# A ring of ten state tiles, an adjacency ring of six slots, and row blocks loaded ahead of most constants

## The chip, the cores and the metric

The kernel runs on one core of a Trainium2 chip. The metric is the device time of one execution in microseconds (us). Three runs of the kernel before gave 2374.92, 2378.16 and 2378.90 us, median 2378.16 us. One further execution was recorded by the hardware profiler; all trace rows below come from it.

## What is computed

`x` is [4096, 256], `adj` is [4096, 4096], all f32.

```python
x = x + relu(a_norm @ layernorm(x) @ W.T + b)       # a_norm = D^-1/2 (adj + I) D^-1/2
x = x + ffn(layernorm(x))
# ffn: h = x @ W_fc1.T + b_fc1                      (4096 x 512)
#      u, z = split(h @ W_in.T)                     (1024 channels each)
#      u = silu(causal conv of 4 taps along the 4096 rows)
#      dt, B, C = split(u @ W_xproj.T);  delta = softplus(dt @ W_dt.T + b_dt)
#      h_t = exp(delta_t * A) * h_(t-1) + (delta_t * u_t) * B_t   16 states per channel, a scan over 4096 rows
#      y = sum over the states of h * C, + u * D;  out = (y * silu(z)) @ W_out.T @ W_fc2.T + b_fc2
```

The recurrence is 1024 channels x 16 states over 4096 rows.

## The kernel before, in words

**Setup.** All 4096 rows are passed once in 32 blocks of 128. For each block SyncE (SP) loads the block's 128x4096 row block of `adj` (`rows`, 2 MB, two buffers, L365), its `x` (L367) and two slices of the transposed adjacency (L369, four buffers). VectorE (DVE) sums the row block (L1192) and does the layernorm statistics (L1195 to L1202), GpSimd (POOL) takes two powers (L466, L467), TensorE (PE) transposes the normalised block (L895), multiplies it by the GNN weight (L901), folds a piece of W_in with W_fc1 (L907) and adds the block's share to the adjacency products of the first 1024 output rows (L882). Before block 4 and later SP waits for `adj0_free`, which PE gives after the products of the block four back; the next row block is queued on SP behind that wait.

Ahead of the loop, SP issues all constants in one list, CONSTS and then PADDED (L357, L360): `winT` (4 MB) first, 1.5 MB of others behind it. PE and DVE both wait until all have landed (`const_landed`, CONST_ALL). PE then makes 128 products of `winT` with the bias `bfc1` (L867) and four groups that open banks (L915); DVE makes `amat`, `fold` and 32 small `taps_w` tiles (L1174 to L1184) ahead of its loop. `taps_w` is first read by PE long after the loop.

**Main part.** The 4096 rows are eight chunks of 512. A chunk is 128 units, x = 0 to 127: two groups of 16 states, and for each state (a step) G = 4 tiles of 128 channels x 512 rows. For each unit ScalarE (ACT) makes the decay `exp(delta*A)` (L711, two PSUM banks), POOL the drive `du*B` (L504, four tiles), and DVE runs the scan (L1263) into `hbuf` and, five units late (ADD_LAG), an add (L1273) of C times a transposed tile into `yT`. PE transposes the four state tiles of a finished step block by block (`turn_h`, L1027): the transposition of unit n needs the whole step scanned, and the add of unit n-2 done (two banks, T_BANKS). ACT copies the last column of the step's four tiles to `state` one step later (`save_state`, L717), for the next chunk.

`hbuf` is two sets of four tiles, chosen by `s % 2`. The scan of a step's first tile (q == 0) waits until all four transpositions of the step two back are done (`t_full`) and its ends are saved (`saved`).

```python
if q == 0:
    if unit or not first:
        dve.wait_ge(t_full, k * UNITS + (g * NS + s) * TB)
    dve.wait_ge(saved, (k + 1) * (NG * NS) + g * NS + s - 1)
```

Everything else is placed by hand at unit numbers, in lists at the head of the file (Y_AT, IN_AT, CONV_AT, DBC_AT, GNN_AT and so on), on each engine's own program order: input projections, conv, gates, output products, and the 64 adjacency products of the chunk two ahead (`gnn_product`, L934, at GNN_AT). For these SP loads a 128x256 adjacency tile (L384) and its 128x256 right side from a scratch tensor (L386) into a ring of ADJ_SLOTS = 8, at ADJ_AT: load v stands six units behind the place of product v-8 and waits for it (`adj_free`). On SP the same order holds the loads of B (`bcast`, L391) and of the conv taps (L406).

Of the kernel before, what the change touches and what calls it, by code (L numbers as in the profile page):

```python
# [8 lines left out]
ACT = mybir.ActivationFunctionType  # L9
ALU = mybir.AluOpType  # L10
AX_X = mybir.AxisListType.X

P = 128
N = 4096
C = 256
DM = 512
DI = 1024
NS = 16
R = 32
T = 512  # L20
NCH = N // T
TB = T // P
CT = DI // P
G = 4
NG = CT // G
# [3 lines left out]
EPS = 1e-5  # L29
HALF = T // 2  # L30
NV = 2 * NJ
ADJ_SLOTS = 8
SETUP_SLOTS = 4
DEC_SLOTS = 2
DRV_SLOTS = 4
B_SLOTS = 4
A_BANKS = 2
D_BANKS = 1
T_BANKS = 2
TAPS = 4  # L40
E = R + 2 * NS
CG = P // TAPS


class Tally:
# [17 lines left out]
    def leave(self, times):  # L63
# [4 lines left out]
UNITS = NG * NS * G  # L68
# [20 lines left out]
GNN_AT = [3, 4, 5, 7, 7, 11, 11, 13, 19, 19, 25, 28, 28, 29, 31, 33, 33, 34, 36, 38, 39, 39, 41, 43, 43, 44, 46, 48, 49, 49, 51, 52,  # L89
          58, 58, 59, 61, 62, 64, 64, 66, 66, 69, 71, 72, 73, 73, 75, 75, 76, 81, 81, 82, 83, 100, 103, 104, 106, 107, 109, 109, 112,  # L90
          113, 114, 115]
# [22 lines left out]
STORE_OUT_AT = 31  # L114
OWN_AT = 12
TAPS_AT = [max(IN_AT[i] + 12, CONV_AT[i - 1] + 5 if i else 0) for i in range(CT)]
ADJ_AT = [4, 4, 4, 6, 6, 8, 8, 8] + [x + 6 for x in GNN_AT[:NV - ADJ_SLOTS]]


def a_uses(last):  # L120
# [64 lines left out]
def build(nc, t):  # L185
    nc.disable_value_cache = True
    ctx = ExitStack()
    with ctx:
        def sb(name, *shape):
            return ctx.enter_context(nc.sbuf_tensor(name, [P, *shape], F32))  # L190

        def sem(name):
            return ctx.enter_context(nc.semaphore(name))
# [11 lines left out]
        taps_w = sb("taps_w", CT, TAPS, CG)  # L205
        ident = sb("ident", P)
        bin_c = sb("bin_c", 2 * CT)
        convw = sb("convw", CT, TAPS)
# [4 lines left out]
        amat = sb("amat", CT, NS)  # L213
# [2 lines left out]
        mhalf = sb("mhalf", TB)  # L216
        dinv = sb("dinv", NJ)

        adj_r = sb("adj_r", ADJ_SLOTS, HALF)
        adj0 = adj_r[:].rearrange("p (b u) t -> p b (u t)", b=SETUP_SLOTS)  # L220
        xin = sb("xin", TB, C)
        xwi = sb("xwi", TB, C)
        x1 = sb("x1", TB, C)
# [12 lines left out]
        state = sb("state", NS, CT)  # L236
        yT = sb("yT", NG, TB, G * P)
        big = sb("big", 14336)
        u = big[:, 0:4096].rearrange("p (i t) -> p i t", t=T)
        hbuf = big[:, 4096:8192].rearrange("p (b q t) -> p b q t", b=2, t=T)  # L240
        zs = big[:, 8192:10240].rearrange("p (q t) -> p q t", t=T)
        du = big[:, 10240:14336].rearrange("p (i t) -> p i t", t=T)
        big2 = sb("big2", 8192)
        delta = big2[:, 0:4096].rearrange("p (i t) -> p i t", t=T)
        xw_r = big2[:, 4096:6144].rearrange("p (b c) -> p b c", c=C)
        drive = big2[:, 6144:8192].rearrange("p (b t) -> p b t", t=T)

        winT = big[:, 0:8192].rearrange("p (m e) -> p m e", m=KT)
        woutM = big[:, 8192:12288].rearrange("p (m d) -> p m d", m=KT)
# [3 lines left out]
        bfc1 = xo[:, 0, FT, 0:KT]  # L253
# [7 lines left out]
        fold = ud[:, 0:CG]  # L261
# [4 lines left out]
        def bank(name):  # L266
# [6 lines left out]
        bank_g01 = [[bank_g, decay[DEC_SLOTS - 1]], bank_t]  # L273


        const_landed = sem("const_landed")
        late_landed = sem("late_landed")
        pool_const = sem("pool_const")
# [52 lines left out]

        block = ctx.enter_context(nc.Block())

        CONSTS = [
            (winT, t["winT"].rearrange("(m p) e -> p m e", p=P)),
            (wfc1, t["wfc1"].rearrange("(m p) f -> p m f", p=P)),
            (bfc1, t["bfc1"]),
            (gnn_w, t["gnn_w"].rearrange("(f p) o -> p f o", p=P)),
            (convw[:], t["conv_w"]), (convw_c[:], t["conv_wc"]), (convb[:], t["conv_b"]), (bdt[:], t["b_dt"]), (dpar[:], t["D"]),
            (amat[:], t["A_log"]),  # L340
# [12 lines left out]
        @block.sync  # L353
        def _(sp):
            sp.sem_inc(out_stored, 32)
            for dst, src in CONSTS:
                sp.dma_start(dst, src).then_inc(const_landed, 16)  # L357
            sp.wait_ge(pool_const, 4)
            for dst, src in PADDED:
                sp.dma_start(dst, src).then_inc(const_landed, 16)  # L360
            with sp.Fori(0, NJ // SETUP_SLOTS) as jp:
                for b in range(SETUP_SLOTS):
                    j = jp * SETUP_SLOTS + b
# [15 lines left out]

            def load_adj(c, v):  # L380
                h, j = v // NJ, v % NJ
                s = v % ADJ_SLOTS
                sp.wait_ge(adj_free, (c - 2) * NV + v + 1)
                sp.dma_start(adj_r[:, s, :],  # L384
                             t["adjT"][j * P:(j + 1) * P, bass.ds(c * T + h * HALF, HALF)]).then_inc(adj_landed[s], 16)
                sp.dma_start(xw_r[:, s, :], xw_dram[j * P:(j + 1) * P, :]).then_inc(adj_landed[s], 16)  # L386
# [153 lines left out]
        def _(act):  # L540
# [12 lines left out]
            for b in range(SETUP_SLOTS):  # L553
                act.sem_inc(xw_stored[b], 16)

            act.wait_ge(const_landed, CONST_ALL)
            nc.scalar.activation(amat[:], amat[:], ACT.Exp).then_inc(act_const, 1)
            nc.scalar.activation(convb[:], convb[:], ACT.Copy, scale=0.5)
# [155 lines left out]
            def save_state(k, g, s):  # L714

                act.wait_ge(scanned, k * UNITS + (g * NS + s + 1) * G + SCAN_FREE)
                nc.scalar.activation(state[:, s, g * G:(g + 1) * G], hbuf[:, s % 2, :, T - 1],  # L717
                                     ACT.Copy).then_inc(saved, 1)

            def beside(k, x, first, last, pre):  # L720

# [120 lines left out]
        def _(pe):  # L842
# [15 lines left out]
            pe.sem_inc(t_full, TB)  # L858
            pe.sem_inc(adj_free, ADJ_SLOTS)
            pe.sem_inc(adj0_free, SETUP_SLOTS)  # L860
            pe.wait_ge(const_landed, CONST_ALL)
            pe.wait_ge(pool_const, 6)

            dst = fill_a()
            for c in range(2 * CT):
                for m in range(KT):
                    mm = nc.tensor.matmul(dst[:, c:c + 1], winT[:, m, c * P:(c + 1) * P], bfc1[:, m:m + 1],  # L867
                                          start=(m == 0), stop=(m == KT - 1))
            mm.then_inc(a_full, 1)
            def fold_out(i):  # L870
                dst = fill_a()
                for m in range(KT):
                    mm = nc.tensor.matmul(dst[:, 0:C], woutM[:, m, i * P:(i + 1) * P], wfc2T[:, m, :],
                                          start=(m == 0), stop=(m == KT - 1))
                mm.then_inc(a_full, 1)
# [49 lines left out]
            def gnn_product(k, v):  # L925

                h, j = v // NJ, v % NJ
                s = v % ADJ_SLOTS
                pe.wait_ge(adj_landed[s], ((k - 2) * (NV // ADJ_SLOTS) + v // ADJ_SLOTS + 1) * 32)
                if j == 0:  # L930
                    pe.wait_ge(g_taken, 2 * k + h)
                for b in range(2):

                    mm = nc.tensor.matmul(bank_g[:, b * C:(b + 1) * C], adj_r[:, s, b * P:(b + 1) * P], xw_r[:, s, :],  # L934
                                          start=(j == 0 and b == 0), stop=False, skip_group_check=True)
                mm.then_inc(adj_free, 1)
                if j == NJ - 1:
                    own_product(k, h, bank_g).then_inc(g_full, 1)
# [81 lines left out]
            def turn_h(k, g, s, b, first):  # L1020
                n = (g * NS + s) * TB + b
                if b == 0:
                    pe.wait_ge(scanned, k * UNITS + (g * NS + s + 1) * G + SCAN_FREE)
                if n >= T_BANKS or not first:
                    pe.wait_ge(t_free, k * UNITS + n - T_BANKS + 1)
                for q in range(G):
                    mm = nc.tensor.transpose(bank_t[b % T_BANKS][:, q * P:(q + 1) * P], hbuf[:, s % 2, q, b * P:(b + 1) * P], ident[:])  # L1027
                mm.then_inc(t_full, 1)

            def turn_y(k, g, b):  # L1030
# [131 lines left out]
        def _(dve):  # L1162
# [7 lines left out]
            dve.sem_inc(d_free, D_BANKS)  # L1170
            dve.sem_inc(scanned, SCAN_FREE)
            dve.sem_inc(rows_free, 2)
            dve.wait_ge(act_const, 1)
            nc.vector.tensor_scalar(amat[:], amat[:], -1.0, None, ALU.mult).then_inc(dve_const, 1)  # L1174
            dve.wait_ge(const_landed, CONST_ALL)
            dve.wait_ge(pool_const, 6)
            nc.vector.tensor_tensor(fold, ident[:, 0:CG], ident[:, CG:2 * CG], ALU.add).then_inc(dve_const, 1)
            for c in range(2, TAPS):
                dve.wait_ge(dve_const, c)
                nc.vector.tensor_tensor(fold, fold, ident[:, c * CG:(c + 1) * CG], ALU.add).then_inc(dve_const, 1)  # L1180
            dve.wait_ge(dve_const, TAPS)
            for i in range(CT):
                for c in range(TAPS):
                    nc.vector.tensor_scalar(taps_w[:, i, c, :], fold, convw[:, i, c:c + 1], None, ALU.mult).then_inc(dve_const, 1)  # L1184

            me.per = 2 * SETUP_SLOTS
            with dve.Fori(0, NJ // SETUP_SLOTS) as jp:
                me.enter(jp)
                for b in range(SETUP_SLOTS):
# [12 lines left out]
                    nc.vector.tensor_scalar(xj[:, b, :], xj[:, b, :], mv[:, b, 0:1], srstd[:, b:b + 1],  # L1202
                                            ALU.subtract, ALU.mult).then_inc(xn_ready, 1)
                me.leave(NJ // SETUP_SLOTS)
            me.per = 3 * TB

            def x1_part(k, h, part, first=False):
# [46 lines left out]

            def scan(k, g, s, q, first):
                unit = (g * NS + s) * G + q
                if q == 0:
                    if unit or not first:
                        dve.wait_ge(t_full, k * UNITS + (g * NS + s) * TB)
                    dve.wait_ge(saved, (k + 1) * (NG * NS) + g * NS + s - 1)  # L1260
                dve.wait_ge(decay_ready, k * UNITS + unit + 1)
                dve.wait_ge(drive_ready, k * UNITS + unit + 1 + DRIVE_FREE)  # L1262
                nc.vector.tensor_tensor_scan(hbuf[:, s % 2, q, :], decay[unit % DEC_SLOTS][:], drive[:, unit % DRV_SLOTS, :],  # L1263
                                             state[:, s, g * G + q:g * G + q + 1], ALU.mult, ALU.add).then_inc(scanned, 1)

            def add_up(k, n, started):
# [139 lines left out]
```

## Time and profile before

| what | value |
|---|---|
| runs | 2374.92, 2378.16, 2378.90 us (median 2378.16) |
| the profiled execution | 2374.14 us |
| its span in the trace | 2372.3 us |
| setup loop on DVE | 25.0 to 260.1 us |
| first scan, last scan start | 337.5, 2345.0 us |
| scans, adds | 1024 each |

The profiled execution's own time is 1.8 us more than its span, and 4.0 us less than the median of the runs. The times in the trace are us from the start of the span. A line such as "[1.09 <-PE bank_t L1027]" says that the engine sat idle 1.09 us before this instruction, until line 1027 on PE released it.

### The profile page before, as it was taken

The page shows a single profiled execution, that of the slowest core. Times are in us where ns is not written, and L with a number is a line of the kernel's source. Part 1 is how long each engine was busy: PE and PEld are TensorE (multiplying, and loading weights), DVE is VectorE, ACT ScalarE, POOL GpSimd, SP SyncE. Part 2 cuts the span into 40 slices and gives each one's busy share as a digit, 9 for nine tenths or more (in the row PEclk, how much of TensorE's full clock was granted, in tenths as well). Part 3 has the DMA queues.
Part 4 walks back from the last instruction along what each step waited for, and adds up shares of the span by engine and source line. Part 5 has one row for each costly group of instructions (what it writes and reads, how often), then busy time and mean ns, then how long its engine had stood idle before and what let it go on. Part 6 is the DMA issues. An engine that isn't in the chain of part 4 may idle for free. (4 is left out here: it accounts for less than half of the span.)

```text
span 2372.3 us, 31216 instructions
## 1 busy us (share of the span) xinstructions
PE 1916.2 (81%) x9224; PEld 1290.9 (54%) x9224; DVE 2204.7 (93%) x2548; ACT 1284.8 (54%) x2284; POOL 1672.8 (71%) x1395
## 2 busy tenths in 40 slices
PE   6998968887898879886988698878988677767676
PEld 5777625554556456554655465545655444445444
DVE  5678449999999999999999999999999999999997
ACT  0212257656665756565755566566657465656442
POOL 1111158878787879787977888787878797788773
PEclk9999989998899979997999799998999787967576
DMA  8999516761577146733674257615771144111110
GB/s 321 390 415 412 196 39 187 195 175 46 156 217 205 46 129 191 213 90 98 171 211 130 82 160 205 176 49 156 209 209 50 42 106 120 54 36 45 36 35 11
DMA packets 229703, 356.57 MB, mean 150 GB/s; under 512 B 27024, under 2 KB 147472, under 8 KB 224944
## 3 DMA queue, kind: packets, MB, share of 16 engines
q1 hardware_dynamic: 215584, 335.62, 46.7%
q10 hardware_dynamic: 13968, 19.16, 2.4%
q8 instruction: 69, 1.13, 0.2%
q14 instruction: 82, 0.67, 0.1%
HBM read 331.33 MB, written 23.34 MB: 150 GB/s over the span
## 5 line engine op out<-in xcount | busy, mean ns | idle before, releaser
L504 POOL TENSOR_TENSOR big<-big,bcast 128x512 f32<-128x512 f32 x1024 | 1296.4, 1277 | 377.7 <-DVE big L1263 376.4
L1263 DVE TENSOR_TENSOR_SCAN big<-decay,state,big 128x512 f32<-128x512 f32 x1024 | 1307.8, 1277 | 38.3 <-POOL big L504 24.2
L711 ACT ACTIVATE decay<-big,amat 128x512 f32<-128x512 f32 x1024 | 707.5, 691 | 798.6 <-DVE big L1263 789.2
L1027 PE MATMUL bank_t<-ident,big 128*128 128x128 f32 x4096 | 736.3, 309 | 378.9 <-DVE yT L1273 363.3
L1027 PEld LDWEIGHTS bank_t<-ident,big 128*128 128x128 f32 x4096 | 509.9, 155 | 821.1 <-DVE yT L1273 539.7
L1273 DVE SCALAR_TENSOR_TENSOR yT<-bank_t,ccol,yT 128x512 f32<-128x512 f32 x1024 | 746.6, 729 | 1.4 <-PE bank_t L1027 1.2
L934 PE MATMUL bank_g<-big,adj_r 128*128 128x256 f32 x1536 | 391.0, 388 | 0.0
L934 PEld LDWEIGHTS bank_g<-big,adj_r 128*128 128x128 f32 x1536 | 279.3, 194 | 50.1 <-issue 22.9
L961 PE MATMUL bank_a<-xlnT,win_c 128*128 128x512 f32 x512 | 273.2, 620 | 11.2 <-ACT big L641 10.4
L494 POOL TENSOR_TENSOR big<-big,th 128x512 f32<-128x512 f32 x128 | 163.4, 1277 | 31.0 <-ACT th L645 28.5
L466 POOL TENSOR_TENSOR ud<-ud,mhalf 128x1 f32<-128x1 f32 x32 | 17.6, 549 | 222.5 <-DVE ud L1200 222.5
L1192 DVE TENSOR_REDUCE ud<-big 128x1 f32<-128x4096 f32 x32 | 141.3, 4415 | 8.8 <-DMA big<-in_adj 8.1
L1044 PE MATMUL bank_d<-wout_c,big 128*128 128x256 f32 x512 | 140.9, 403 | 2.0 <-DVE xo L1290 0.9
L1044 PEld LDWEIGHTS bank_d<-wout_c,big 128*128 128x128 f32 x512 | 94.1, 204 | 12.7 <-DVE big L1282 2.7
L961 PEld LDWEIGHTS bank_a<-xlnT,win_c 128*128 128x128 f32 x512 | 83.6, 198 | 25.0 <-ACT big L641 16.0
L487 POOL TENSOR_TENSOR big<-big 128x512 f32<-128x512 f32 x64 | 81.3, 1271 | 5.7 <-ACT big L682 5.7
L489 POOL TENSOR_TENSOR big<-big 128x512 f32<-128x512 f32 x64 | 81.3, 1271 | 5.0
L1018 PE MATMUL bank_a<-dbc,wdt 128*128 128x512 f32 x128 | 72.1, 650 | 11.0 <-ACT big L676 5.9
L645 ACT ACTIVATE th<-th 128x512 f32<-128x512 f32 x124 | 76.8, 619 | 0.0
L573 ACT ACTIVATE xwi<-bank_a 128x256 f32<-128x256 f32 x32 | 12.3, 383 | 111.2 <-PE bank_a L895 111.2
L986 PE MATMUL bank_a<-taps,taps_w 128*32 128x512 f32 x448 | 60.9, 616 | 0.0
L882 PE MATMUL bank_t<-x,taps 128*128 128x256 f32 x256 | 60.5, 379 | 0.0
(111 smaller groups left out, 1586.3 us busy)
## 6 DMA issues: line engine op xcount, KB each, us to landing
big<-in_adj SPq DMA_DIRECT2D x32, 2048.0 KB, 9.0
bcast<-b_scratch SPq DMA_DIRECT2D x256, 256.0 KB, 3.6
taps<-pre_scratch SPq DMA_DIRECT2D x224, 256.0 KB, 5.2
adj_r<-in_adjT SPq DMA_DIRECT2D x384, 128.0 KB, 3.2
big<-xw_scratch SPq DMA_DIRECT2D x384, 128.0 KB, 3.6
pre_scratch<-upre ACTq DMA_DIRECT2D x56, 256.0 KB, 5.9
adj_r<-in_adjT SPq DMA_DIRECT2D x32, 256.0 KB, 8.3
taps<-in_adjT SPq DMA_DIRECT2D x32, 256.0 KB, 8.9
```

The source lines that it names most:

```text
L487: nc.gpsimd.tensor_tensor(delta[:, i, :], delta[:, i, :], du[:, i, :], ALU.add).then_inc(delta_ready, 1)
L489: nc.gpsimd.tensor_tensor(du[:, i, :], delta[:, i, :], u[:, i, :], ALU.mult).then_inc(du_ready, 1)
L494: nc.gpsimd.tensor_tensor(dst, dst, th[:, use % 2, :], ALU.mult).then_inc(silu_done, 1)
L504: nc.gpsimd.tensor_tensor(drive[:, unit % DRV_SLOTS, :], du[:, g * G + q, :], bcast[:, s % B_SLOTS, :], ALU.mult).then_inc(drive_ready, 1)
L711: nc.scalar.activation(decay[unit % DEC_SLOTS][:], delta[:, g * G + q, :], ACT.Exp, scale=amat[:, g * G + q, s:s + 1]).then_inc(decay_read ...
L934: mm = nc.tensor.matmul(bank_g[:, b * C:(b + 1) * C], adj_r[:, s, b * P:(b + 1) * P], xw_r[:, s, :], start=(j == 0 and b == 0), stop=False ...
L961: mm = nc.tensor.matmul(dst[:], win_c[:, f, c * P:(c + 1) * P], xlnT[:, bass.ds((k % 2) * FT + f, 1), :].rearrange("p o t -> p (o t)"), st ...
L1027: mm = nc.tensor.transpose(bank_t[b % T_BANKS][:, q * P:(q + 1) * P], hbuf[:, s % 2, q, b * P:(b + 1) * P], ident[:])
L1044: mm = nc.tensor.matmul(dst[:, (b % 2) * C:(b % 2 + 1) * C], zs[:, q, b * P:(b + 1) * P], wout_c[:, g * G + q, :], start=(q == 0), stop=(q ...
L1192: nc.vector.reduce_sum(stat[:, b, 0:1], rows[:, b % 2, :], AX_X).then_inc(rows_free, 1)
L1263: nc.vector.tensor_tensor_scan(hbuf[:, s % 2, q, :], decay[unit % DEC_SLOTS][:], drive[:, unit % DRV_SLOTS, :], state[:, s, g * G + q:g * ...
L1273: nc.vector.scalar_tensor_tensor(yT[:, g, b, :], bank_t[b % T_BANKS][:], ccol[:, bass.ds((k % 2) * TB + b, 1), s], yT[:, g, b, :], ALU.mul ...
```

## The change

Three things. (1) `hbuf` becomes a ring of ten single tiles: eight in the old place, one in the fourth row of the adjacency buffer, one in the room that two slots of `xw_r` leave. Unit number modulo 10 picks the tile. DVE now waits at q == 2 of a step, for the same transpositions and the same saved ends as it waited for at q == 0. `save_state` reads four tiles that no longer always lie side by side: where the step starts at ring place 6 or 8, it takes three ACTIVATE instructions in place of one. (2) ADJ_SLOTS goes from 8 to 6; load v now stands six units behind product v-6. (3) SP issues only `bfc1` and `winT` ahead of the row blocks, on a semaphore of their own, and PE starts its 128 bias products after these two; the twelve other constants go out on ACT's DMA queue. PE waits for them after the bias products; DVE makes `amat`, `fold` and `taps_w` after the setup loop.

```diff
-ADJ_SLOTS = 8
+ADJ_SLOTS = 6
+H_EIGHT = 8
+H_SLOTS = 10
...
-ADJ_AT = [4, 4, 4, 6, 6, 8, 8, 8] + [x + 6 for x in GNN_AT[:NV - ADJ_SLOTS]]
+ADJ_AT = [4, 4, 4, 6, 8, 8] + [x + 6 for x in GNN_AT[:NV - ADJ_SLOTS]]
...
+        hbuf = [h8[:, b, :] for b in range(H_EIGHT)] + [adj_all[:, SETUP_SLOTS - 1, :], big2[:, 6144 - T:6144]]
...
+        FIRST = [
+            (bfc1, t["bfc1"]),
+            (winT, t["winT"].rearrange("(m p) e -> p m e", p=P)),
+        ]
         CONSTS = [
-            (winT, t["winT"].rearrange("(m p) e -> p m e", p=P)),
             (wfc1, t["wfc1"].rearrange("(m p) f -> p m f", p=P)),
-            (bfc1, t["bfc1"]),
...
         def _(sp):
-            for dst, src in CONSTS:
-                sp.dma_start(dst, src).then_inc(const_landed, 16)
-            sp.wait_ge(pool_const, 4)
-            for dst, src in PADDED:
-                sp.dma_start(dst, src).then_inc(const_landed, 16)
+            for dst, src in FIRST:
+                sp.dma_start(dst, src).then_inc(first_landed, 16)
...
+            for dst, src in CONSTS:
+                act.dma_start(dst, src).then_inc(const_landed, 16)
+            act.wait_ge(pool_const, 4)
+            for dst, src in PADDED:
+                act.dma_start(dst, src).then_inc(const_landed, 16)
             act.wait_ge(const_landed, CONST_ALL)
...
             def save_state(k, g, s):
-                nc.scalar.activation(state[:, s, g * G:(g + 1) * G], hbuf[:, s % 2, :, T - 1],
-                                     ACT.Copy).then_inc(saved, 1)
+                p = (k * UNITS + (g * NS + s) * G) % H_SLOTS
+                for q, n in {6: [(0, 2), (2, 1), (3, 1)], 8: [(0, 1), (1, 1), (2, 2)]}.get(p, [(0, G)]):
+                    b = (p + q) % H_SLOTS
+                    ends = h8[:, b:b + n, T - 1] if b < H_EIGHT else hbuf[b][:, T - 1:T]
+                    op = nc.scalar.activation(state[:, s, g * G + q:g * G + q + n], ends, ACT.Copy)
+                op.then_inc(saved, 1)
...
-            pe.wait_ge(const_landed, CONST_ALL)
-            pe.wait_ge(pool_const, 6)
+            pe.wait_ge(first_landed, 16 * len(FIRST))
...
             mm.then_inc(a_full, 1)
+            pe.wait_ge(const_landed, CONST_ALL)
+            pe.wait_ge(pool_const, 6)
...
             def scan(k, g, s, q, first):
-                if q == 0:
-                    if unit or not first:
-                        dve.wait_ge(t_full, k * UNITS + (g * NS + s) * TB)
-                    dve.wait_ge(saved, (k + 1) * (NG * NS) + g * NS + s - 1)
+                tile = k * UNITS + unit
+                if q == H_SLOTS % G and tile >= H_SLOTS:
+                    dve.wait_ge(t_full, tile - H_SLOTS + 2 * TB)
+                    dve.wait_ge(saved, (tile - H_SLOTS) // G + 1 + NG * NS)
```

The block that makes `amat`, `fold` and `taps_w` on DVE (L1173 to L1184) stands, unchanged, behind the setup loop. The loads, the product and the transpositions index their ring by the running count over all chunks in place of the count within one.

## Rows read from the trace of the kernel before

**Rows 1.** The page, part 1: busy time, share of the span, instructions of each engine
```profile
PE 1916.2 (81%) x9224; PEld 1290.9 (54%) x9224; DVE 2204.7 (93%) x2548; ACT 1284.8 (54%) x2284; POOL 1672.8 (71%) x1395
```

**Rows 2.** Waits of DVE, whole run: waiter, released by: us in total, times, longest
```profile
DVE big L1263 <- PE bank_t L1027: 13.6, 18, 1.3
DVE x L1216 <- PE bank_g L945: 14.6, 1, 14.6
...
DVE yT L1273 <- PE bank_t L1027: 1.2, 3, 0.6
```

**Rows 3.** The page, part 5, the scan: busy, mean ns | idle before, releaser
```profile
L1263 DVE TENSOR_TENSOR_SCAN big<-decay,state,big 128x512 f32<-128x512 f32 x1024 | 1307.8, 1277 | 38.3 <-POOL big L504 24.2
```

**Rows 4.** Timeline, 0 to 60 us: start, us, engine, line [idle before <-releaser]
```profile
0.82 0.44 SPq L357 DMA_DIRECT2D big<-in_winT  x1
...
13.53 1.86 SPq L360 DMA_DIRECT2D wdt<-in_wdtT  x1
15.79 0.36 SPq L365 DMA_DIRECT2D big<-in_adj  x1
...
19.22 27.46 PE L867 MATMUL bank_a<-xo,big 128*128 128x1 f32 x128 [19.22 <-DMA wdt<-in_wdtT]
...
20.36 4.76 DVE L1184 TENSOR_SCALAR taps_w<-ud,convw 128x32 f32<-128x32 f32 x32
25.03 4.41 DVE L1192 TENSOR_REDUCE ud<-big 128x1 f32<-128x4096 f32 x1
```

**Rows 5.** DMA issues: count, KB each, median us from issue to landing
```profile
big<-in_winT SPq DMA_DIRECT2D x1, 4096.0 KB, 12.4
```

**Rows 6.** Windows: busy time of PE, PEld, DVE, ACT, POOL; clock, DMA share, GB/s
```profile
0.00:10.00 10.00, 0.00 (x0) 0.00 (x0) 0.00 (x0) 1.28 (x1) 2.23 (x10) 1.00 0.81 315
10.00:19.00 9.00, 0.00 (x0) 0.00 (x0) 0.00 (x0) 0.00 (x0) 0.00 (x0) 1.00 1.13 338
```

**Rows 7.** Timeline, 46 to 90 us: PE's first block, and what SP and DVE wait for
```profile
52.44 0.38 PE L895 MATMUL bank_a<-ident,xin 128*128 128x128 f32 x2
...
59.32 0.33 SPq L367 DMA_DIRECT2D xin<-in_x  x1
...
71.28 4.42 DVE L1192 TENSOR_REDUCE ud<-big 128x1 f32<-128x4096 f32 x1 [7.39 <-DMA big<-in_adj]
```

**Rows 8.** Timeline of PE and DVE at two stalls of one chunk
```profile
1783.99 0.60 PE L1027 MATMUL bank_t<-ident,big 128*128 128x128 f32 x4
...
1786.16 1.11 PE L1027 MATMUL bank_t<-ident,big 128*128 128x128 f32 x8
...
1799.84 0.66 PE L1027 MATMUL bank_t<-ident,big 128*128 128x128 f32 x4
...
1784.63 1.28 DVE L1263 TENSOR_TENSOR_SCAN big<-decay,state,big 128x512 f32<-128x512 f32 x1 [1.09 <-PE bank_t L1027]
1785.83 0.73 DVE L1273 SCALAR_TENSOR_TENSOR yT<-bank_t,ccol,yT 128x512 f32<-128x512 f32 x1
...
1800.53 1.28 DVE L1263 TENSOR_TENSOR_SCAN big<-decay,state,big 128x512 f32<-128x512 f32 x1 [0.54 <-PE bank_t L1027]
```

**Rows 9.** Timeline of ACT, then of DVE, where a decay comes latest in a chunk
```profile
394.24 0.69 ACT L711 ACTIVATE decay<-big,amat 128x512 f32<-128x512 f32 x1 [0.40 <-ACT upre L627]
394.87 0.19 ACT L717 ACTIVATE state<-big 128x4 f32<-128x4 f32 x1
394.97 0.67 ACT L711 ACTIVATE decay<-big,amat 128x512 f32<-128x512 f32 x1
...
395.34 1.27 DVE L1263 TENSOR_TENSOR_SCAN big<-decay,state,big 128x512 f32<-128x512 f32 x1
```

**Rows 10.** Adjacency ring: a load of SP, the product pair at unit 75, landing of L386
```profile
742.04 0.60 SPq L386 DMA_DIRECT2D big<-xw_scratch  x1
...
748.79 1.89 PE L934 MATMUL bank_g<-big,adj_r 128*128 128x256 f32 x8
...
DMA to landing us min/median/max: 2.0/3.6/8.1
```

More of the change, by code:

```diff
@@ L217, in build @@
         dinv = sb("dinv", NJ)
-        adj_r = sb("adj_r", ADJ_SLOTS, HALF)
-        adj0 = adj_r[:].rearrange("p (b u) t -> p b (u t)", b=SETUP_SLOTS)
+        adj_all = sb("adj_all", SETUP_SLOTS, T)
+        adj_r = adj_all[:].rearrange("p b (u t) -> p (b u) t", u=2)
+        adj0 = adj_all[:]
         xin = sb("xin", TB, C)
@@ L239, in build @@
         u = big[:, 0:4096].rearrange("p (i t) -> p i t", t=T)
-        hbuf = big[:, 4096:8192].rearrange("p (b q t) -> p b q t", b=2, t=T)
+        h8 = big[:, 4096:8192].rearrange("p (b t) -> p b t", t=T)
         zs = big[:, 8192:10240].rearrange("p (q t) -> p q t", t=T)
@@ L244, in build @@
         delta = big2[:, 0:4096].rearrange("p (i t) -> p i t", t=T)
-        xw_r = big2[:, 4096:6144].rearrange("p (b c) -> p b c", c=C)
+        xw_r = big2[:, 4096:4096 + ADJ_SLOTS * C].rearrange("p (b c) -> p b c", c=C)
         drive = big2[:, 6144:8192].rearrange("p (b t) -> p b t", t=T)
+        hbuf = [h8[:, b, :] for b in range(H_EIGHT)] + [adj_all[:, SETUP_SLOTS - 1, :], big2[:, 6144 - T:6144]]
         winT = big[:, 0:8192].rearrange("p (m e) -> p m e", m=KT)
@@ L273, in build @@
         bank_g01 = [[bank_g, decay[DEC_SLOTS - 1]], bank_t]
+        first_landed = sem("first_landed")
         const_landed = sem("const_landed")
@@ L381, in load_adj @@
                 h, j = v // NJ, v % NJ
-                s = v % ADJ_SLOTS
+                s = ((c - 2) * NV + v) % ADJ_SLOTS
                 sp.wait_ge(adj_free, (c - 2) * NV + v + 1)
@@ L927, in gnn_product @@
                 h, j = v // NJ, v % NJ
-                s = v % ADJ_SLOTS
-                pe.wait_ge(adj_landed[s], ((k - 2) * (NV // ADJ_SLOTS) + v // ADJ_SLOTS + 1) * 32)
+                s = ((k - 2) * NV + v) % ADJ_SLOTS
+                pe.wait_ge(adj_landed[s], (((k - 2) * NV + v) // ADJ_SLOTS + 1) * 32)
                 if j == 0:
@@ L1026, in turn_h @@
                 for q in range(G):
-                    mm = nc.tensor.transpose(bank_t[b % T_BANKS][:, q * P:(q + 1) * P], hbuf[:, s % 2, q, b * P:(b + 1) * P], ident[:])
+                    mm = nc.tensor.transpose(bank_t[b % T_BANKS][:, q * P:(q + 1) * P], hbuf[(k * UNITS + n - b + q) % H_SLOTS][:, b * P:(b + 1) * P], ident[:])
                 mm.then_inc(t_full, 1)
@@ L1172, in _ @@
             dve.sem_inc(rows_free, 2)
[L1173 to L1184, printed above, removed]
             me.per = 2 * SETUP_SLOTS
@@ L1204, in _ @@
                 me.leave(NJ // SETUP_SLOTS)
+            dve.wait_ge(act_const, 1)
+            nc.vector.tensor_scalar(amat[:], amat[:], -1.0, None, ALU.mult).then_inc(dve_const, 1)
+            dve.wait_ge(const_landed, CONST_ALL)
+            dve.wait_ge(pool_const, 6)
+            nc.vector.tensor_tensor(fold, ident[:, 0:CG], ident[:, CG:2 * CG], ALU.add).then_inc(dve_const, 1)
+            for c in range(2, TAPS):
+                dve.wait_ge(dve_const, c)
+                nc.vector.tensor_tensor(fold, fold, ident[:, c * CG:(c + 1) * CG], ALU.add).then_inc(dve_const, 1)
+            dve.wait_ge(dve_const, TAPS)
+            for i in range(CT):
+                for c in range(TAPS):
+                    nc.vector.tensor_scalar(taps_w[:, i, c, :], fold, convw[:, i, c:c + 1], None, ALU.mult).then_inc(dve_const, 1)
             me.per = 3 * TB
@@ L1256, in scan @@
                 unit = (g * NS + s) * G + q
-                if q == 0:
-                    if unit or not first:
-                        dve.wait_ge(t_full, k * UNITS + (g * NS + s) * TB)
-                    dve.wait_ge(saved, (k + 1) * (NG * NS) + g * NS + s - 1)
+                tile = k * UNITS + unit
+                if q == H_SLOTS % G and tile >= H_SLOTS:
+                    dve.wait_ge(t_full, tile - H_SLOTS + 2 * TB)
+                    dve.wait_ge(saved, (tile - H_SLOTS) // G + 1 + NG * NS)
                 dve.wait_ge(decay_ready, k * UNITS + unit + 1)
                 dve.wait_ge(drive_ready, k * UNITS + unit + 1 + DRIVE_FREE)
-                nc.vector.tensor_tensor_scan(hbuf[:, s % 2, q, :], decay[unit % DEC_SLOTS][:], drive[:, unit % DRV_SLOTS, :],
+                nc.vector.tensor_tensor_scan(hbuf[tile % H_SLOTS], decay[unit % DEC_SLOTS][:], drive[:, unit % DRV_SLOTS, :],
                                              state[:, s, g * G + q:g * G + q + 1], ALU.mult, ALU.add).then_inc(scanned, 1)
```

## The prediction

> **What bounds the kernel now.** I read the page's busy times first. DVE is busy 93% of the span, POOL 71%, PE 81% [rows 1]; the scan alone is 1308 us [rows 3]. So the main part goes at DVE's pace, and what can be gained there is what DVE sits idle. The view of waits for DVE answers that: over the whole main part its scans wait 13.6 us for PE's transpositions, 18 times, never over 1.3 us, and its adds 1.2 us [rows 2]. The other idle time of the scans, 24.2 us, is for POOL's drives [rows 3] and falls in the first scans of the first chunk, which this change does not touch. Then I read the timeline at the stalls. They are two in each of the first six chunks, 1.09 and 0.54 us [rows 8], together 9.8 us; the last two chunks hold the other 3.8 us.
>
> For the setup I read the timeline from 0 us on. Nothing computes until the last constant has landed at 19.2 us; then PE works 27.5 us on the bias products [rows 4] and reaches its first block at about 52 us [rows 7]. DVE could start at 19.2 too, does 5.3 us of small constant work and sums its first row block at 25.03 [rows 4]. But DVE is not what holds the start: it runs four blocks ahead and then stands. The load of block 4's `x` goes out at 59.32, when PE has finished its first block; row block 5 is queued behind it and lands at 71.28, after 7.39 us of waiting on DVE [rows 7]. From there DVE goes through without a gap worth naming, 7 us a block. So the end of the setup is set by the chain constants, bias products, PE's first block. Each us by which PE starts its bias products earlier is a us off the whole.
>
> **The change, part by part.**
>
> *Ring of ten tiles.* The same transpositions are waited for two scans later in program order. Take the stall of 1.09 us [rows 8]. The scan could have started at 1783.54; the transposition that it waited for ended at 1784.6. The tile is now another one, so the scan runs at once, and its slot is over at about 1784.73 (1.19 us from its start to the start of the add behind it, 1784.63 to 1785.83). The add behind needs the same transposition, done just then: no wait. The next scan follows, and the next add is due 1.84 us after the last (0.64 for the add, 1.19 for the scan), at 1786.5. Its transposition is the first half of PE's pair that starts at 1786.16, done at about 1786.75: 0.26 us of wait come back. PE was late here for work of its own, so being early does not hurry it. At the 0.54 stall the transposition ends at 1800.50 and the add behind the scan would come 1.19 us after 1799.99: nothing comes back. A chunk thus gains 1.09 - 0.26 + 0.54 = 1.37, six of them 8.2 us. Of the last two chunks' 3.8 us I take 3.4, by the same two cases. Sum 11.6 us. Ends: all of rows 2 at most, 14.8 us; at least 8, if each longer stall of 1 us gives back half of itself.
>
> *Saving the ends.* A step begins at ring place 0, 4, 8, 2 or 6 in turn, so 2 of 5 saves become three instructions: 102 saves of 255, 204 more ACTIVATEs. A save lasts 0.19 us, but the decay behind it starts 0.10 us after it [rows 9]: 20 to 39 us more on ACT, which is busy 54% [rows 1]. Behind them in ACT's order stands the next decay, and the scan waits for that. The tightest decay of a chunk ends at 394.93 and its scan starts at 395.34: 0.41 us to spare [rows 9]; that one has no save between it and the table load that makes it late. The others mostly have over 1 us, and two more pieces cost 0.2 to 0.38. Cost nothing; cover: this spare time. A save is also needed before the scan two steps later, over 7 us off.
>
> *Adjacency ring of six.* The places on SP stay as they were, since load v stands behind product v-6 as it stood behind v-8: at each place SP now loads the tile of two products before. SP issues the same 128 DMAs a chunk at the same times and waits the same, so loads of B and of taps behind them don't move. What shrinks is the lead. The shortest is at unit 75: the load that goes out at 742.04 will be that of the second product of the pair that starts at 748.79 [rows 10]. That is 6.8 us and 0.9 more for the first product, against 3.6 us to land in the median and 8.1 at the longest [rows 10]. Cost nothing; if every load took 8.1 us, this product and one more place at units 43 and 44 would be up to 1.4 us late in six chunks, 16 us at most.
>
> *The start.* Out of the way of PE go all constants but `winT` and `bfc1`. `winT`, issued at 0.82, landed 12.4 us later, at 13.2 [rows 4, 5]. It is now issued about 0.5 us later, so 13.7 is the early end: 5.5 us gained. The late end: the 1.5 MB of other constants are issued at the same time from ACT's queue and take their bytes first. All constants are 5.7 MB; 3.15 MB had moved by 10 us, and the rate then was 338 GB/s [rows 6], so 2.6 MB more are through at 17.7. Gain then 1.5 us; and zero if their small rows cost as much as they do now (they have landed at 19.2). I take 16.2, between the two and nearer to sharing, since both queues are filled within the first microseconds: 3.0 us.
> The rows cannot show two queues that both want the DMA engines at the start. The Trainium skill (DMA: Bandwidth & Descriptors, Queues, rings and completion order) says that each DMA engine takes turns between queues packet by packet; this speaks against the change, for a constant on ACT's queue then is not behind `winT` but beside it, and the sum would have 1.5 us here in place of 3.0.
> The row blocks come behind `winT` on SP as before: DVE sums the first at 18 to 21 us, but stands again before block 4, so this is worth nothing by itself. DVE's 5.3 us of constant work move behind its loop, in front of a wait of 14.6 us for PE [rows 2]: nothing, and 9 us of cover left. PE waits for the other constants after 27.5 us of bias products, at about 44 us: they should have landed by 30. ACT's fourteen issues stand before its first work, which comes at 46 us now.
>
> **Sum.** 11.6 + 3.0 = 14.6 us. Against the profiled execution's 2374.14 this gives 2359.5; the median of the runs stands 4.0 us above it, so 2363.6 against 2378.16 us (-0.6%). A measurement of this kernel tells about 0.2%, 4.8 us, from no change.
>
> **The rivals.**
> (a) *Sharing at the start.* The constants on ACT's queue delay `winT` by all their bytes or more: start gain 1.5 to 0, time 2365.1 to 2366.6. For it: DMA share is already 0.81 in the first 10 us and full after that [rows 6]. Against: only 1.5 MB. This is the case that the page above gives.
> (b) *The wait only moves to the add.* If PE, once late, stays late, the adds wait for what the scans waited for, and the ring gives 1.5 us in place of 11.6: 2373.7, no change to be told. It would also be so if the waits were not for the tile but for PE's work itself. For it: the first add after a 1.09 us stall has nothing to spare [rows 8]. Against: 0.6 us of spare at the 0.54 us stalls, and PE soon waits for DVE again.
> (c) *Saving in pieces reaches the scan*, the slower side. If the extra pieces delay the decays that DVE waits for, each of the 204 costs 0.10 to 0.19: 20 to 39 us, less 14.6, is 2384 to 2402. It decides from where a decay has less than 0.2 us to spare; the tightest row has 0.41 [rows 9].
> (d) *The adjacency ring runs dry* at units 43 and 75: up to 16 us back, 2379, no change. It decides when a load takes over 6.8 us where the median is 3.6 [rows 10].
>
> **How the numbers follow.** Forecast 0.62, (a) 0.16, (b) 0.09, (c) 0.05, (d) 0.05, and 0.03 for what no row shows, put on the slower side but for 0.01. The first two and that 0.01 are faster: 0.79. (b) and (d): 0.14. Slower: 0.07. Range: the greatest gain of both parts is 14.8 + 5.5 = 20.3 us, 2358, and the runs scatter 3 us below their median: 2355. The high end takes in (a), the least gain of the ring, and (b): 2374. I give 2363.
>
> **What would show it.** In the changed profile: the bias products start at 16 us (13.7 to 17.7) and PE's first block, the wait before row block 5 and the end of DVE's loop are earlier by the same; the scans' wait for PE's transpositions is gone or under 1 us in all, and the adds' wait grows from 1.2 to 3 or 4 us; PE has no wait for the adjacency DMA; ACT shows 204 more save pieces and DVE none for ACT. It is wrong if the adds wait 10 us or more, if the scans wait for decays, or if the first block of PE is not earlier than 51 us.

## The result, and the profile after

Six runs of the changed kernel took 2366.78 to 2371.37 us, median 2368.49; the kernel before had 2376.59 over six runs. The ratio is 0.9967, with a 95% interval of 0.9957 to 0.9977: about 8 us faster, where 14.6 were forecast. The profiled execution of the changed kernel took 2371.37 us, the slowest of its six, and that of the kernel before 2374.14, faster than any of its six. So the two traces lie only 3 us apart where the medians lie 8 apart.

The trace falls into two parts that went opposite ways. The main part first: waits of DVE over the whole run of the changed kernel (waiter, released by: us in total, times, longest).

```profile
DVE ud L1196 <- DMA big<-in_adj: 34.0, 12, 20.7
DVE big L1280 <- POOL big L510: 24.4, 3, 18.3
...
DVE st L1199 <- DMA xin<-in_x: 11.4, 1, 11.4
...
DVE x L1232 <- PE bank_g L962: 9.1, 1, 9.1
...
DVE yT L1290 <- PE bank_t L1044: 2.9, 11, 0.6
```

No line says that a scan waits for PE's transpositions any more; before, it was 13.6 us [rows 2]. The adds' wait went from 1.2 to 2.9 us. This is the timeline of PE and DVE at the stall of [rows 8], in the changed kernel:

```profile
1786.04 1.28 DVE L1280 TENSOR_TENSOR_SCAN big<-decay,state,big 128x512 f32<-128x512 f32 x1
...
1786.57 0.60 PE L1044 MATMUL bank_t<-ident,big 128*128 128x128 f32 x4
...
1787.23 0.74 DVE L1290 SCALAR_TENSOR_TENSOR yT<-bank_t,ccol,yT 128x512 f32<-128x512 f32 x1
...
1789.28 0.49 PE L1044 MATMUL bank_t<-ident,big 128*128 128x128 f32 x3
1789.37 0.75 DVE L1290 SCALAR_TENSOR_TENSOR yT<-bank_t,ccol,yT 128x512 f32<-128x512 f32 x1 [0.22 <-PE bank_t L1044]
```

The scan starts without a wait at 1786.04, ahead of the transposition at 1786.57 that it would have had to wait for; the add behind it comes when that one is done, again without a wait; only the next add waits, 0.22 us (forecast 0.26). Around the shorter stall of [rows 8] neither scan nor add waits. From the first scan to the start of the last one the main part took 1994.5 us, before 2007.4 (337.54 to 2344.96): 12.9 us less. These are the two scans:

```profile
347.49 1.28 DVE L1280 TENSOR_TENSOR_SCAN big<-decay,state,big 128x512 f32<-128x512 f32 x1 [18.32 <-POOL big L510]
...
2342.03 1.28 DVE L1280 TENSOR_TENSOR_SCAN big<-decay,state,big 128x512 f32<-128x512 f32 x1
```

The pieces of the saves are all there, 204 more instructions and 19.1 us more on ACT than in [rows 1], and DVE has no wait for a decay. The page's busy times:

```profile
PE 1911.3 (81%) x9224; PEld 1292.6 (55%) x9224; DVE 2204.7 (93%) x2548; ACT 1303.9 (55%) x2488; POOL 1674.5 (71%) x1395
```

The setup went the other way. Timeline of the changed kernel, 0 to 66 us:

```profile
1.26 0.43 SPq L365 DMA_DIRECT2D big<-in_winT  x1
...
2.08 0.36 SPq L371 DMA_DIRECT2D big<-in_adj  x1
...
10.57 7.56 ACTq L563 DMA_DIRECT2D fc_b<-in_b_fc  x1
...
15.38 27.46 PE L881 MATMUL bank_a<-xo,big 128*128 128x1 f32 x128 [15.38 <-DMA big<-in_winT]
...
18.81 14.17 ACTq L566 DMA_DIRECT2D wdt<-in_wdtT  x1
20.70 4.42 DVE L1196 TENSOR_REDUCE ud<-big 128x1 f32<-128x4096 f32 x1 [20.70 <-DMA big<-in_adj]
...
52.40 2.08 PE L932 MATMUL bank_g<-big,state 128*128 128x512 f32 x2 [9.55 <-DMA wdt<-in_wdtT]
...
58.89 0.38 PE L912 MATMUL bank_a<-ident,xin 128*128 128x128 f32 x2
...
65.77 0.33 SPq L373 DMA_DIRECT2D xin<-in_x  x1
```

PE's bias products start 3.8 us earlier, as meant. But then PE stands 9.55 us for the last constant, `wdt`, and its first block comes at 58.89 in place of 52.44 [rows 7]. The constants on ACT's queue took this long from issue to landing (DMA issues of the changed kernel: count, KB, median us):

```profile
big<-in_winT SPq DMA_DIRECT2D x1, 4096.0 KB, 14.1
...
big<-in_wfc ACTq DMA_DIRECT2D x1, 512.0 KB, 15.4
...
xo<-in_gnn_w ACTq DMA_DIRECT2D x1, 256.0 KB, 19.9
wx<-in_wxT ACTq DMA_DIRECT2D x1, 256.0 KB, 27.4
...
fc_b<-in_b_fc ACTq DMA_DIRECT2D x1, 128.0 KB, 27.0
wdt<-in_wdtT ACTq DMA_DIRECT2D x1, 128.0 KB, 33.5
```

`wdt` is 128 KB and took 33.5 us; 14.17 us of these are its issue, which held ACT. It landed at 52.3, where before all constants had landed at 19.2 [rows 4]. DVE sums its first row block 4.3 us earlier, and stands all the longer for block 4's `x` (11.4 us in the waits). The first scan is 9.95 us later than before. Of these, 6.45 are PE's first block; 3.3 came in the passing of the blocks, from PE's first block to the last row sum (it starts at 262.77), 203.9 us against 200.6; the last 0.2 came behind it. More on that stretch under "What stays open".

### The profile page after: what moved, and what is told of

It is laid out like the page before. It is cut to its first block and busy times, and to the rows that moved or that the text cites. A ratio compares the mean times of both kernels' runs of the same rounds, so it can differ in the third digit from the quotient of the medians.

```text
span 2369.3 us, 31419 instructions
## 1 busy us (share of the span) xinstructions
PE 1911.3 (81%) x9224; PEld 1292.6 (55%) x9224; DVE 2204.7 (93%) x2548; ACT 1303.9 (55%) x2488; POOL 1674.5 (71%) x1395
## 5 line engine op out<-in xcount | busy, mean ns | idle before, releaser
L1280 DVE TENSOR_TENSOR_SCAN big<-decay,state,big 128x512 f32<-128x512 f32 x922 | 1173.9, 1273 | 24.6 <-POOL big L510 24.4
L1044 PE MATMUL bank_t<-ident,big 128*128 128x128 f32 x3688 | 702.0, 308 | 306.2 <-DVE yT L1290 290.3
L1044 PEld LDWEIGHTS bank_t<-ident,big 128*128 128x128 f32 x3688 | 473.1, 155 | 664.1 <-DVE yT L1290 430.4
L951 PE MATMUL bank_g<-big,adj_all 128*128 128x256 f32 x1536 | 390.0, 387 | 0.7 <-DMA big<-xw_scratch 0.7
L951 PEld LDWEIGHTS bank_g<-big,adj_all 128*128 128x128 f32 x1536 | 279.5, 195 | 51.1 <-issue 22.9
L1044 PE MATMUL bank_t<-ident,adj_all 128*128 128x128 f32 x408 | 129.0, 316 | 66.3 <-DVE yT L1290 65.8
L1044 PEld LDWEIGHTS bank_t<-ident,adj_all 128*128 128x128 f32 x408 | 62.0, 152 | 144.4 <-DVE yT L1290 102.2
L1280 DVE TENSOR_TENSOR_SCAN adj_all<-decay,state,big 128x512 f32<-128x512 f32 x102 | 129.8, 1273 | 0.0
L1061 PEld LDWEIGHTS bank_d<-wout_c,big 128*128 128x128 f32 x512 | 92.9, 201 | 11.9 <-DVE big L1299 2.2
```

Of the source, the lines that this page charges most:

```text
L1061: mm = nc.tensor.matmul(dst[:, (b % 2) * C:(b % 2 + 1) * C], zs[:, q, b * P:(b + 1) * P], wout_c[:, g * G + q, :], start=(q == 0), stop=(q ...
L1280: nc.vector.tensor_tensor_scan(hbuf[tile % H_SLOTS], decay[unit % DEC_SLOTS][:], drive[:, unit % DRV_SLOTS, :], state[:, s, g * G + q:g * ...
```

## The experiments

The kernel before was run anew beside each group of four: median 2377.2 us beside the first four, 2375.3 beside the other four. The changed kernel was not, so a difference from it, or between the groups, can be off by some 2 us. Where a difference in us is given, it is between medians of runs, if nothing else is said; each ratio is to the kernel before of the same group. The code is cut to the lines that matter.

**The ring alone.** Start as before, ring of ten, adjacency ring of six. Against the changed kernel (DVE's block of constants also stands ahead of the setup loop again):

```diff
-            for dst, src in FIRST:
-                sp.dma_start(dst, src).then_inc(first_landed, 16)
-
+            for dst, src in CONSTS:
+                sp.dma_start(dst, src).then_inc(const_landed, 16)
+            sp.wait_ge(pool_const, 4)
+            for dst, src in PADDED:
+                sp.dma_start(dst, src).then_inc(const_landed, 16)
...
-            pe.wait_ge(first_landed, 16 * len(FIRST))
+            pe.wait_ge(const_landed, CONST_ALL)
+            pe.wait_ge(pool_const, 6)
```

> The ring of ten and the adjacency ring of six, with the start as it was. Theory (the ring pays about 12 us and the new start costs): PE's first block at 52.4 us and the first scan at 337.5 as before, idle time of scans and adds for PE's transpositions about 3 us in all in place of 14.8, time 11 to 13 us below the kernel before, 2363 to 2366. Rival (the ring pays little, and the 8 us between the medians come from elsewhere): within 4 us of before.

Measured: 2362.9 us against 2377.2, ratio 0.9939 (0.9926 to 0.9953). Main part, first to last scan, 1994.4 us. Waits of DVE in this kernel:

```profile
DVE x L1225 <- PE bank_g L954: 14.6, 1, 14.6
...
DVE ud L1201 <- DMA big<-in_adj: 9.1, 5, 8.1
...
DVE yT L1283 <- PE bank_t L1036: 2.9, 11, 0.6
```

The ring pays 14.3 us in the runs, a little over the 11 to 13 expected, and 13.0 in the trace's main part. The main part tells it without the setup: over all ten traces it is 2006.8 to 2008.6 us in the five kernels with the old wait, and 1994.1 to 1995.5 in the five with the new one. PE's first block was at 52.71, but the first scan at 341.1 and not, as expected, at 337.5: the stretch from PE's first block to the last row sum took 202.8 us, with the start of the kernel before. In the three other traces with that start the first scan comes at 340.2 to 342.4, so it is the trace of the kernel before that is early, by about 3 us.

**The new start alone.** Rings as before. Against the kernel before (DVE's block of constants also moves behind the setup loop):

```diff
+            for dst, src in FIRST:
+                sp.dma_start(dst, src).then_inc(first_landed, 16)
...
+            for dst, src in CONSTS:
+                act.dma_start(dst, src).then_inc(const_landed, 16)
+            act.wait_ge(pool_const, 4)
+            for dst, src in PADDED:
+                act.dma_start(dst, src).then_inc(const_landed, 16)
...
-            pe.wait_ge(const_landed, CONST_ALL)
-            pe.wait_ge(pool_const, 6)
+            pe.wait_ge(first_landed, 16 * len(FIRST))
...
             mm.then_inc(a_full, 1)
+            pe.wait_ge(const_landed, CONST_ALL)
+            pe.wait_ge(pool_const, 6)
```

> The new start alone, rings as before. Theory (late constants hold PE after the bias products): bias products start at 15 to 16 us, PE then waits about 10 us for the last constant, PE's first block at 57 to 60, first scan 4 to 10 us later than before, time 3 to 10 us above before. Rival (the 9.7 us later end of the setup in the changed kernel is chance of one execution): within 2 us of before or below it.

Measured: 2380.9 us against 2377.2, ratio 1.0014 (1.0005 to 1.0023): slower, at the small end of what was expected. Its timeline shows the same wait:

```profile
52.36 2.07 PE L923 MATMUL bank_g<-big,state 128*128 128x512 f32 x2 [9.42 <-DMA wdt<-in_wdtT]
...
58.78 0.38 PE L903 MATMUL bank_a<-ident,xin 128*128 128x128 f32 x2
```

The first scan comes at 344.9. So the new start costs about 4 to 6 us: 3.7 here (1.2 to 5.5 by the interval), and 5.6 between the ring alone (2362.9) and the changed kernel (2368.5), which did not run side by side. The two parts measured alone give 14.3 less 3.7, or 10.6 us, against the 8 measured together; the intervals allow that.

**One queue.** The changed kernel, but the other constants stand on SP between `winT` and the row blocks.

```diff
             for dst, src in FIRST:
                 sp.dma_start(dst, src).then_inc(first_landed, 16)
+            for dst, src in CONSTS:
+                sp.dma_start(dst, src).then_inc(const_landed, 16)
+            sp.wait_ge(pool_const, 4)
+            for dst, src in PADDED:
+                sp.dma_start(dst, src).then_inc(const_landed, 16)
...
-            for dst, src in CONSTS:
-                act.dma_start(dst, src).then_inc(const_landed, 16)
-            act.wait_ge(pool_const, 4)
-            for dst, src in PADDED:
-                act.dma_start(dst, src).then_inc(const_landed, 16)
```

> The changed kernel, but the twelve other constants go out on SP's queue, behind winT and ahead of the row blocks; PE still starts its bias products after winT and bfc1. Theory (turns between the two queues put the constants behind row blocks): bias products start at about 14, all constants landed by 19 to 20, no wait of PE after the bias products, PE's first block at 47 to 48, end of the setup 4 to 5 us earlier than before, time 2358 to 2361. Rival (the later start of the setup loop's DMAs or another thing sets the end of the setup, not PE's first block): setup ends no earlier than before, time 2363 to 2366.

Measured: 2357.3 us, ratio 0.9918 (0.9904 to 0.9931), a little under what was expected. Timeline:

```profile
14.35 27.47 PE L880 MATMUL bank_a<-xo,big 128*128 128x1 f32 x128 [14.35 <-DMA big<-in_winT]
16.77 0.36 SPq L375 DMA_DIRECT2D big<-in_adj  x1
...
20.24 0.31 ACT L567 ACTIVATE amat<-amat 128x128 f32<-128x128 f32 x1 [17.67 <-DMA wdt<-in_wdtT]
...
24.94 4.42 DVE L1195 TENSOR_REDUCE ud<-big 128x1 f32<-128x4096 f32 x1 [24.94 <-DMA big<-in_adj]
...
41.68 2.05 PE L931 MATMUL bank_g<-big,state 128*128 128x512 f32 x2
...
48.17 0.38 PE L911 MATMUL bank_a<-ident,xin 128*128 128x128 f32 x2
```

`wdt` has landed at 20.2, PE goes from the bias products to the next group without a wait, and its first block is 4.3 us earlier than before. DVE starts where it started before, and that costs nothing. This kernel beats both: 11 us under the changed one, 20 under the one before.

**Row blocks held back.** Constants on ACT's queue, as in the changed kernel; SP waits for them ahead of the first row block.

```diff
             for dst, src in FIRST:
                 sp.dma_start(dst, src).then_inc(first_landed, 16)
+            sp.wait_ge(const_landed, CONST_ALL)
```

> The changed kernel, constants on ACT's queue, but SP holds the row blocks back until all constants have landed. Theory (it is the row blocks beside them that delay the constants): the last constant lands by 20 to 22 us in place of 52, PE's first block at 48 to 50, time 2359 to 2363. Rival (ACT's queue or its issue is slow by itself, for small rows): the last constant lands after 35 us with nothing else in flight, PE's first block not before 52, time 2366 or more.

Measured: 2357.6 us, ratio 0.9917 (0.9904 to 0.9931), a little under what was expected. Timeline, and the landing of two constants:

```profile
13.35 0.46 ACTq L566 DMA_DIRECT2D wx<-in_wxT  x1
13.84 2.63 ACTq L566 DMA_DIRECT2D wdt<-in_wdtT  x1
...
15.82 27.46 PE L881 MATMUL bank_a<-xo,big 128*128 128x1 f32 x128 [15.82 <-DMA big<-in_winT]
...
19.67 0.31 ACT L568 ACTIVATE amat<-amat 128x128 f32<-128x128 f32 x1 [1.88 <-DMA wdt<-in_wdtT]
...
20.01 0.36 SPq L371 DMA_DIRECT2D big<-in_adj  x1
...
49.20 0.38 PE L912 MATMUL bank_a<-ident,xin 128*128 128x128 f32 x2
```

```profile
wx<-in_wxT ACTq DMA_DIRECT2D x1, 256.0 KB, 5.6
...
wdt<-in_wdtT ACTq DMA_DIRECT2D x1, 128.0 KB, 5.8
```

The same queue and the same constants, and `wdt` lands in 5.8 us in place of 33.5. ACT's queue is not slow by itself: it is the row blocks beside it. What it is in them that slows the constants (their bytes, the size of their rows, or the full queue in which an issue is held) these runs do not separate.

**The two last constants waited for later.** The changed kernel, but `wx` and `wdt` have a semaphore of their own, which PE waits for after the setup.

```diff
-        CONST_ALL = 16 * (len(CONSTS) + len(PADDED))
+        CONST_ALL = 16 * len(CONSTS)
...
             for dst, src in PADDED:
-                act.dma_start(dst, src).then_inc(const_landed, 16)
+                act.dma_start(dst, src).then_inc(padded_landed, 16)
...
             pe.wait_ge(dve_const, 4 + 4 * CT)
+            pe.wait_ge(padded_landed, 16 * len(PADDED))
```

> The changed kernel, but the two last constants on ACT's queue (wx and wdt, first used after the setup) are waited for only there; PE waits after the bias products for the ten ahead of them. Theory (constants beside row blocks come one by one, the tenth about 15 us before the last): the ten have landed by 38 us, no wait of PE after the bias products, PE's first block at 49 to 50, time 2358 to 2363. Rival (all of ACT's queue is as late as its last transfer, or the row blocks' own pace sets the end): PE's first block after 55, time 2366 or more.

Measured: 2357.7 us, ratio 0.9927 (0.9914 to 0.9941), just under what was expected. Timeline:

```profile
37.36 0.31 ACT L569 ACTIVATE amat<-amat 128x128 f32<-128x128 f32 x1 [3.01 <-DMA fc_b<-in_b_fc]
...
42.88 2.05 PE L933 MATMUL bank_g<-big,state 128*128 128x512 f32 x2
...
49.34 0.38 PE L913 MATMUL bank_a<-ident,xin 128*128 128x128 f32 x2
```

With the queues as in the changed kernel, the ten constants ahead are there at 37.4 and PE does not wait. So the whole loss of the start hung on a wait for two constants that nobody needs before the setup is over.

**The old wait on the new ring.** The ring-only kernel with its ten tiles, waiting at q == 0 again.

```diff
-                if q == H_SLOTS % G and tile >= H_SLOTS:
-                    dve.wait_ge(t_full, tile - H_SLOTS + 2 * TB)
-                    dve.wait_ge(saved, (tile - H_SLOTS) // G + 1 + NG * NS)
+                if q == 0 and tile >= H_SLOTS:
+                    dve.wait_ge(t_full, tile)
+                    dve.wait_ge(saved, tile // G - 1 + NG * NS)
```

> The ring-only kernel, its ten tiles kept, but DVE waits for the transpositions and saves of the step two back at q == 0 again. Theory (the gain is the two scans by which the wait comes later, not the tiles' places or the smaller adjacency ring): the stalls of 1.09 and 0.54 us in each of six chunks are back, 13 to 14 us of waits at the scans, time within 3 us of before. Rival (something else in the ring change brings the 14 us, other addresses or other loads): time stays near 2363.

Measured: 2376.8 us against 2375.3, ratio 1.0003 (0.9994 to 1.0012). The waits of the scans are back, 13.9 us in two lines, since the tile in the adjacency buffer has a name of its own:

```profile
DVE big L1273 <- PE bank_t L1036: 11.0, 13, 1.3
...
DVE adj_all L1273 <- PE bank_t L1036: 2.9, 4, 1.1
```

So the gain is the two scans by which the wait comes later; of the rest of the ring (other addresses, saves in pieces, fewer adjacency slots) nothing can be told.

**The adjacency ring of six alone.**

```diff
-ADJ_SLOTS = 8
+ADJ_SLOTS = 6
-ADJ_AT = [4, 4, 4, 6, 6, 8, 8, 8] + [x + 6 for x in GNN_AT[:NV - ADJ_SLOTS]]
+ADJ_AT = [4, 4, 4, 6, 8, 8] + [x + 6 for x in GNN_AT[:NV - ADJ_SLOTS]]
```

> The kernel before with an adjacency ring of six slots and nothing else. Theory (the shortest lead is 6.8 us against 3.6 to land): no wait of PE for the adjacency loads beyond 1 us in all, time within 3 us of before. Rival (the ring runs dry at units 43 and 75): PE waits for these loads in six chunks, time up to 16 us above before.

Measured: 2376.4 us, ratio 1.0003 (0.9994 to 1.0012). PE's weight loads wait for these transfers twice and its matmuls once, a little more than the bound of 1 us that was expected; no loss of time can be told:

```profile
PEld bank_g L935 <- DMA big<-xw_scratch: 1.3, 2, 0.9
...
PE bank_g L935 <- DMA big<-xw_scratch: 0.5, 1, 0.5
```

**Saves in four pieces.** The kernel before with 765 more ACTIVATEs.

```diff
-                nc.scalar.activation(state[:, s, g * G:(g + 1) * G], hbuf[:, s % 2, :, T - 1],
-                                     ACT.Copy).then_inc(saved, 1)
+                for q in range(G):
+                    op = nc.scalar.activation(state[:, s, g * G + q:g * G + q + 1], hbuf[:, s % 2, q, T - 1:T], ACT.Copy)
+                op.then_inc(saved, 1)
```

> The kernel before, with every save of four ends made in four ACTIVATEs in place of one: 765 more, where the change adds 204. Theory (they lie in spare time of ACT): ACT busier by 75 to 145 us, no wait of DVE for a decay, time within 3 us of before. Rival (pieces reach the scan): DVE waits for decays and the time is 10 us or more above before.

Measured: 2376.5 us, ratio 1.0005 (0.9995 to 1.0014). The page's busy times, and the group of the saves (busy, mean ns of one | idle before):

```profile
PE 1921.4 (81%) x9224; PEld 1299.0 (55%) x9224; DVE 2204.9 (93%) x2548; ACT 1353.4 (57%) x3049; POOL 1672.7 (70%) x1395
...
L718 ACT ACTIVATE state<-big 128x1 f32<-128x1 f32 x1020 | 119.2, 190 | 0.0
```

ACT is busy 1353.4 us where it was 1284.8 [rows 1], 69 us more, or 0.09 for each piece, a little under the 75 to 145 expected, and DVE has no wait for a decay. Nearly four times the pieces of the change cost nothing that can be told, so its 204 are free as far as these runs can tell.

## Why the prediction was right and wrong

**What bounds the kernel** held: idle time of DVE in the main part, and the chain to PE's first block in the setup. The three kernels without the wait (one queue, row blocks held back, last constants waited for later) moved PE's first block by 3.1 to 4.3 us earlier and, by their ratios, gained 3 to 5 us over the ring alone; the changed kernel moved it 6.45 later and lost 5.6, or 6.7 by the ratios.

**Ring of ten** held, step by step: no wait at the scan, 0.22 us back at the add after the longer stall, nothing at the other. Forecast 11.6 us; measured 12.9 in the main part of the trace, 14.3 between medians. The term was a little too small: the waits went from 14.8 to 2.9, 11.9 less, and the rest is not assigned. The adds' wait, 2.9, is just under the 3 to 4 forecast. Rival (b), that the wait only moves to the add, fell.

**Saving the ends** held: 19.1 us more on ACT against 20 to 39 forecast, and no scan waits for it. **Adjacency ring** held in its cost: nothing that can be told. The sign "PE has no wait for the adjacency DMA" did not quite come: in the changed kernel PE's weight loads wait 1.6 us in three places and its matmuls 0.7 in one, where the kernel before had none. Each was measured alone. Rivals (c) and (d) fell.

**The start** is the step that failed, with its sign. PE's start on its bias products was forecast well, but "each us by which PE starts its bias products earlier is a us off the whole" holds only while nothing waits behind them. The sentence that missed was that PE waits for the other constants "at about 44 us: they should have landed by 30". They landed at 52.3, and PE stood 9.55 us for them. I had worked out what the constants do to `winT` (forecast start of the bias products 16.2, measured 15.38), by bytes, and did not work out what the row blocks do to the constants. `winT` is over at 15 us, but then 2 MB row blocks follow without a pause (the DMA share is 0.99 from 15 to 52 us), and the constants stand beside them. In place of a gain of 3.0 us it was a loss of 3.7 to 5.6. A row block is 128 rows of 16 KB; `wx` is 1024 rows of 256 bytes, and `wdt`, 32 rows of 4 KB, stands behind `wx` in its queue. That the small rows lose against the large ones is a guess from this: no run changed the size of a row. The rule of the Trainium skill that I cited for `winT` (DMA: Bandwidth & Descriptors, Queues, rings and completion order: the DMA engines take turns between queues packet by packet) bears on this wait even more; 33.5 us beside row blocks against 5.8 without them agrees with it. Rival (a) named the sharing, but let it fall on `winT`, which came at 15.38 and not at 17.7 or later; on the wait where sharing cost, neither it nor any other rival put a price. The prediction did list "the first block of PE is not earlier than 51 us" as a sign that it was wrong, and that sign came. The sentence on ACT has slips that cost nothing: twelve issues stand on its queue, not fourteen, and its first ACTIVATE before made `amat` at 19.2 us, not at 46; in the changed kernel that one came at 52.4, and no wait of DVE names it.

The time of 2363 was 5.5 us too low. That it is inside the range of 2355 to 2374 is luck: the range was wide for rivals (a) and (b), which did not come true, and nothing in it stood for a start that costs time.

**What stays open.** From PE's first block to the last row sum the ten traces take 199.9 to 204.5 us, and the differences go with no change clearly: 200.6, 202.8, 202.7, 202.5 and 204.5 for the five with the start of before; 203.9, 201.5 and 203.0 for the three with two queues side by side; 199.9 and 200.5 for the two with the constants out of the way. In this stretch the DMA share is 0.98 to 1.02 (60 to 250 us). The five with one and the same start lie up to 3.9 us apart, more than the 3.3 us between the two traces first compared, so I take these for scatter from one execution to the next; but there is one trace of each kernel, and a small effect of the start is not ruled out. Why constants beside row blocks are so late, by bytes, rows or a held issue, is open too.

## What to carry to other kernels

Here, moving small transfers to a second queue did not take them off the path of the large ones, nor the large ones off theirs: a wait that covers all of them ends with the last to land, so give what is needed later a semaphore of its own, or keep the order in one queue. When a wait for a buffer is short and rare, first read how late its releaser is beyond the next instruction that needs the same data anyway: two tiles more can be enough, and the trace before says how much comes back.

When a transfer is moved, ask of each wait that names it what else is in flight at that time, not only at the time of its issue.

## What the runs showed of the hardware that was not expected

A 128 KB load took 33.5 us from the start of its issue to landing with 2 MB row blocks in flight on the other queue, against 5.8 us without. Its issue alone held ScalarE's queue for 14.17 us of these, against 2.63. ScalarE thereby started nothing until 33 us, which no one needed.

128x1 ACTIVATEs in a row added 0.09 us of busy time each, though each shows 0.19; that is the low end of what the prediction took from [rows 9].
